# Graph layers on one core: edge tables by chunks of 128, sums and counts of the attention loop in one product, one-hots by per-partition comparisons

**Trace summary.** The page is one execution under the profiler, slowest core; times in us unless marked ns, Lnnn a source line. Parts: engine busy times, 40 slices in busy tenths (PEclk is TensorE's granted clock), DMA queues, the critical chain, the costliest instruction groups (busy, mean ns, idle before and its releaser), DMA issues. The chain is left out here.

```text
span 3545.7 us, 59651 instructions
## 1 busy us (share of the span) xinstructions
PE 2925.5 (83%) x11648; PEld 1495.4 (42%) x11649; DVE 2381.9 (67%) x4592; ACT 1625.2 (46%) x6212; POOL 1870.1 (53%) x1929
## 2 busy tenths in 40 slices
PE   4987777767777774999999999999999999999860
PEld 2442222222222221788874444444444444444410
DVE  4643333333333334555548999999999999999976
ACT  2530000000000001222228999999999999999830
POOL 1017777777777772111116555555555555555376
PEclk9997777787777776999999999999999999999985
DMA  2447777777777773344439898898988888898648
GB/s 88 146 143 207 207 207 207 207 208 207 208 208 208 207 207 120 135 149 149 148 132 334 311 312 307 311 314 309 310 310 309 310 307 311 311 310 309 232 139 284
DMA packets 263475, 828.03 MB, mean 234 GB/s; under 512 B 35237, under 2 KB 35239, under 8 KB 263402
## 3 DMA queue, kind: packets, MB, share of 16 engines
q0 software_dynamic: 197504, 693.22, 60.3%
q1 hardware_dynamic: 58910, 121.60, 10.2%
q10 hardware_dynamic: 7020, 12.80, 0.9%
HBM read 750.45 MB, written 77.83 MB: 234 GB/s over the span
## 5 line engine op out<-in xcount | busy, mean ns | idle before, releaser
L1064 POOL DMA_INDIRECT kv<-kv_d,src_t x880 | 827.7, 941 | 677.3 <-PE psw L1204 509.9
L822 POOL DMA_INDIRECT rows<-y_d,src_t x880 | 844.5, 960 | 485.1 <-issue 246.4
L1085 ACT ACTIVATE kv<-kv,wgt 128x64 f32<-128x64 f32 x4400 | 1096.9, 334 | 0.0
L1201 PE MATMUL psa<-kv,hot 128*128 128x512 f32 x1760 | 863.6, 613 | 29.1 <-ACT kv L1085 27.9
L909 PE MATMUL pss<-rows,hot 128*128 128x512 f16 x1760 | 564.0, 452 | 270.8 <-DMA rows<-y_d,src_t 248.2
L1110 DVE TENSOR_TENSOR kv<-kv,ps_q 128x1024 f32<-128x1024 f32 x440 | 533.0, 1211 | 35.5 <-PE ps_q L1185 20.0
L1123 DVE TENSOR_REDUCE score<-kv 128x16 f32<-128x1024 f32 x440 | 531.2, 1207 | 0.0
L1007 ACT ACTIVATE var<-var 128x512 f32<-128x512 f32 x2 | 1.3, 629 | 1136.6 <-DVE var L994 1136.6
L1201 PEld LDWEIGHTS psa<-kv,hot 128*128 128x128 f32 x1760 | 303.9, 190 | 395.6 <-issue 386.2
L1185 PE MATMUL ps_q<-sums,hotT 128*128 x1760 | 453.9, 381 | 0.0
L843 DVE TENSOR_SCALAR rd<-psc 128x1 f32 (+1 forms) x49 | 7.7, 158 | 545.7 <-PE psc L911 545.7
(11 more groups left out here) (186 smaller groups left out, 3401.7 us busy)
## 6 DMA issues: line engine op xcount, KB each, us to landing
kv_d<-o_sb SPq DMA_DIRECT2D x49, 512.0 KB, 2.8
rows<-y_d,src_t POOLq DMA_INDIRECT x880, 3.7
kv<-kv_d,src_t POOLq DMA_INDIRECT x880, 5.3
y_d<-y SPq DMA_DIRECT2D x49, 256.0 KB, 2.0
x_d<-x_sb SPq DMA_DIRECT2D x49, 256.0 KB, 3.3
h_d<-h SPq DMA_DIRECT2D x49, 256.0 KB, 3.4
h1b<-h_d SPq DMA_DIRECT2D x49, 256.0 KB, 2.9
x1b<-x_d SPq DMA_DIRECT2D x49, 256.0 KB, 4.4
```

What stands on the lines that cost most here:

```text
L822: pool.indirect_dma_start(rows[:, u, g, :], None, y_d[0:N, :], bass.IndirectOffsetOnAxis(src_t[:, m:m + 1], 0)).then_inc(rows_in[u], 16)
L1064: pool.indirect_dma_start(kv[:, u, g, :], None, kv_d[0:N, :], bass.IndirectOffsetOnAxis(src_t[:, m:m + 1], 0)).then_inc(rows_in[u], 16)
L1085: last = nc.scalar.mul(v, v, wgt[:, u, g * HEADS + h:g * HEADS + h + 1])
L1201: nc.tensor.matmul(pss[:, ds(par, D)], hot[:, u, g, :].bitcast(F32), kv[:, u, g, D:2 * D], start=False, stop=(g == G - 1), skip_group_chec ...
```

**Starting point.**

| what | value |
|---|---|
| time, median of 3 runs | 3551.44 us (3551.43 to 3554.19) |
| profiled execution, its span | 3545.7 us, 59,651 instructions |
| busy: TensorE, VectorE, ScalarE, GpSimd | 2925.5, 2381.9, 1625.2, 1870.1 us |
| HBM read, written | 750.45 MB, 77.83 MB |

**Reference program.**

```python
h = relu(layernorm(x))
# layer 0
agg = segment_sum(h[src], dst, 6250)
deg = segment_sum(ones, dst, 6250)
o = relu(agg / maximum(deg, 1)[:, None] @ W_l.T + b_l + h @ W_r.T)
x = x + batchnorm(o) * gamma + beta
# layer 1
h = relu(layernorm(x))
Q, K, V = h @ Wq, h @ Wk, h @ Wv                       # 8 heads of 64
score = exp(clip(einsum('ehd,ehd->eh', K[src], Q[dst]) / 8, -5, 5))
wV = segment_sum(V[src] * score[..., None], dst, 6250)
Z  = segment_sum(score, dst, 6250)
h2 = h + wV / (Z + 1e-6)
x = x + batchnorm(h2) * bn_gamma + bn_beta
```

**Change tried.**

- Tables: one entry for each chunk of 128 edges instead of each group of 256. There are 782 + 48 chunks, a step takes two neighbouring ones (which may lie in different windows), and 832 chunks are 416 steps. The tables' rows have 896 entries instead of 512, filled by 14 gathers instead of 8.
- Both loops: the conditions that open a window (TensorE) and empty one (VectorE) are evaluated twice a step, once for each chunk. In `aggregate` each gather waits for its own chunk's buffer and has its own semaphore.
- `attend`: the exponentials are written into the last columns of the used-up keys, in front of the values, and one product of 4 + 256 columns gives counts and sums; there are two for each chunk. `parts` and its two operations are gone. The one-hots are plain float32, each made by one comparison with a per-partition operand. They are turned into the PSUM of `ps_q`, which has to wait for the multiplication that read it.
- `dense` stores keys and values of a node as two alternating halves.

```diff
-    GE = G * P
-    GROUPS = -(-E // GE)
+    GROUPS = -(-E // P)
-    ITERS = -(-(GROUPS + WINDOWS - 1) // U)
+    ITERS = -(-(GROUPS + WINDOWS - 1) // (G * U))
     STEPS = ITERS * U
-    TCH = -(-(STEPS + U) // P)
+    CHUNKS = STEPS * G
+    TCH = -(-(CHUNKS + U) // P)
...
# aggregate, gathers
-            pool.wait_ge(ps_made, s + 1)
             for g in range(G):
                 m = s * G + g
+                pool.wait_ge(ps_made, m + 1)
...
# attend, ScalarE
-    nc.scalar.copy(hotT[:, u % 2, :], ps_h[:, 0:G * P]).then_inc(copied, 1)
+    nc.scalar.copy(hotT[:, u % 2, :], ps_q[u % 2][:, 0:G * P]).then_inc(copied, 1)
...
-    nc.scalar.activation(wgt[:, u, :], score[:, u, :], ACT.Exp).then_inc(weighed, 1)
+    nc.scalar.activation(weights(u), score[:, u, :].rearrange("p (b h) -> p b h", h=HH), ACT.Exp).then_inc(weighed, 1)
     act.wait_ge(weighed, s + 1)
-    act.wait_ge(ps_made, s + U - 3)
-    nc.scalar.copy(parts[:, u % 4, :, 0, :], wgt[:, u, :].rearrange("p (g h) -> p g h", g=G)).then_inc(high, 1)
...
# attend, VectorE
-    nc.vector.tensor_tensor(hot[:, u, :, :], lane[:, :].unsqueeze(1).to_broadcast([P, G, P]),
-                            rel_t[:, ds(s * G, G)].unsqueeze(2).to_broadcast([P, G, P]),
-                            ALU.is_equal).then_inc(hot_made, 1)
+    for g in range(G):
+        last = nc.vector.tensor_scalar(hot[:, u, g, :], lane[:, :], rel_t[:, ds(s * G + g, 1)], None, ALU.is_equal)
+    last.then_inc(hot_made, 1)
...
-    dve.wait_ge(high, s + 1)
-    nc.vector.tensor_tensor(parts[:, u % 4, :, 1, :], wgt[:, u, :].rearrange("p (g h) -> p g h", g=G),
-                            parts[:, u % 4, :, 0, :].bitcast(F32), ALU.subtract).then_inc(by_dve, 1)
...
+    def flush_if(m, new):
+        with dve.If(new):
+            ...
+            dve.wait_ge(ps_made, m + G * U)
+            alone(dve)
+            flush(at, par)
     def flush_ended(s, i, u):
+        first_m = s * G - 1
...
+        new = load_values(mybir.EngineType.DVE, new_t, first_m, G, 1)
+        for g in range(G):
+            flush_if(first_m + g, new[g])
...
# attend, TensorE: turn
-    pe.wait_ge(copied, s + 1)
+    pe.wait_ge(multiplied, s + 1)
     for g in range(G):
-        last = nc.tensor.transpose(ps_h[:, g * P:(g + 1) * P], hot[:, u, g, :].bitcast(F32), ident[:, :])
+        last = nc.tensor.transpose(ps_q[u % 2][:, g * P:(g + 1) * P], hot[:, u, g, :], ident[:, :])
...
# attend, TensorE: total
     for g in range(G):
-        nc.tensor.matmul(pss[:, ds(par, D)], hot[:, u, g, :].bitcast(F32), kv[:, u, g, D:2 * D],
-                         start=False, stop=(g == G - 1), skip_group_check=True)
-    for g in range(G):
-        last = nc.tensor.matmul(psc[:, 0:2 * HEADS], hot[:, u, g, :], parts[:, u % 4, g, :, :].rearrange("p t h -> p (t h)"),
-                                start=False, stop=(g == G - 1), skip_group_check=True)
-    last.then_inc(ps_made, 1)
+        with pe.If(new[g]):
+            ...
+        if g == 0:
+            pe.wait_ge(by_act, s + 1)
+            pe.wait_ge(by_dve, s + 1)
+        for a in range(2):
+            last = nc.tensor.matmul(acc[:, ds(par[g] * 2 + a * D, ACC)], hot[:, u, g, :],
+                                    blocks(u)[:, 2 * g + a, HALF - HH:2 * HALF],
+                                    start=False, stop=True, skip_group_check=True)
+        last.then_inc(ps_made, 1)
```

More of the change, by code:

```diff
@@ L40, in build @@
     G = 2
-    GE = G * P
-    GROUPS = -(-E // GE)
+    GROUPS = -(-E // P)
     U = 8
-    H = 2
-    ITERS = -(-(GROUPS + WINDOWS - 1) // U)
+    ITERS = -(-(GROUPS + WINDOWS - 1) // (G * U))
     STEPS = ITERS * U
-    TCH = -(-(STEPS + U) // P)
+    CHUNKS = STEPS * G
+    TCH = -(-(CHUNKS + U) // P)
     TS = TCH * P
-    TAIL = (GROUPS + 1) * GE - E
+    TAIL = (GROUPS + 1) * P - E
+    HALF = D // 2
+    HH = HEADS // 2
+    ACC = HH + HALF
     OUTSIDE = 1 << 14
@@ L53, in build @@
     FOURS = WINDOWS // NB
-    assert WINDOWS * WIDTH < 1 << 15 and N <= OUTSIDE and WINDOWS == 2 * PAIRS + 1 == NB * FOURS + 1 and TS <= 512 and GROUPS <= 512 and D == 512
-    src_pad = nc.dram_tensor("src_pad", (GROUPS + 1, GE), I32).ap()
-    dst_pad = nc.dram_tensor("dst_pad", (GROUPS + 1, GE), I32).ap()
+    assert WINDOWS * WIDTH < 1 << 15 and N <= OUTSIDE and WINDOWS == 2 * PAIRS + 1 == NB * FOURS + 1 and TS <= 1024 and GROUPS <= 1024 and D == 512 and HALF + HH <= 512
+    src_pad = nc.dram_tensor("src_pad", (GROUPS + 1, P), I32).ap()
+    dst_pad = nc.dram_tensor("dst_pad", (GROUPS + 1, P), I32).ap()
     y_d = nc.dram_tensor("y_d", (WINDOWS * P, 2 * D), F16).ap()
@@ L78, in build @@
         sums = sb(life, "sums", [P, WINDOWS * WIDTH])
-        src_t = sb(life, "src_t", [P, TS * G], I32)
-        rel_t = sb(life, "rel_t", [P, TS * G])
+        src_t = sb(life, "src_t", [P, TS], I32)
+        rel_t = sb(life, "rel_t", [P, TS])
         col_t = sb(life, "col_t", [1, TS], I16)
@@ L124, in prepare @@
                 win_col = sb(ctx, "win_col", [P, TCH])
[L125 to L129, removed]
+                eidx = sb(ctx, "eidx", [P, 2, TCH, P], I32)
+                rel = sb(ctx, "rel", [P, TCH, P])
+                idf = sb(ctx, "idf", [P, TCH, P])
+                ps_f = pb(ctx, "ps_f", [P, 1024])
+                ps_b = pb(ctx, "ps_b", [P, 1024])
                 ps_c = pb(ctx, "ps_c", [P, 512])
@@ L182, in _ @@
                         pe.wait_ge(first_f, 1)
-                        nc.tensor.matmul(ps_f[:, 0:GROUPS], ones[0:1, :], first[0:1, :], start=True, stop=True).then_inc(first_b, 1)
+                        for at in range(0, GROUPS, 512):
+                            n = min(512, GROUPS - at)
+                            last = nc.tensor.matmul(ps_f[:, at:at + n], ones[0:1, :], first[0:1, at:at + n], start=True, stop=True)
+                        last.then_inc(first_b, 1)
                         pe.wait_ge(counted, 1)
-                        nc.tensor.matmul(ps_b[:, 0:TS], ones[0:WINDOWS - 1, :], passed[0:WINDOWS - 1, :],
-                                         start=True, stop=True).then_inc(summed_b, 1)
+                        for at in range(0, TS, 512):
+                            n = min(512, TS - at)
+                            last = nc.tensor.matmul(ps_b[:, at:at + n], ones[0:WINDOWS - 1, :], passed[0:WINDOWS - 1, at:at + n],
+                                                    start=True, stop=True)
+                        last.then_inc(summed_b, 1)
                         pe.wait_ge(table_row, 1)
@@ L192, in _ @@
                         last.then_inc(cols_ps, 1)
-                        for n, (table, c) in enumerate((t, c) for t in range(2) for c in range(TCH)):
-                            if n < TCH:
-                                pe.wait_ge(masked, c + 1)
+                        for n, (table, c0) in enumerate((t, c) for t in range(2) for c in range(0, TCH, 4)):
+                            if table == 0:
+                                pe.wait_ge(masked, min(c0 + 4, TCH))
                             if n >= 2:
                                 pe.wait_ge(stored, n - 1)
-                            given = (rel, idf)[table][:, c, :]
-                            for g in range(G):
-                                last = nc.tensor.transpose(ps_t[n % 2][:, g * P:(g + 1) * P],
-                                                           given[:, g * P:(g + 1) * P], ident[:, :])
+                            for c in range(c0, min(c0 + 4, TCH)):
+                                last = nc.tensor.transpose(ps_t[n % 2][:, (c - c0) * P:(c - c0 + 1) * P],
+                                                           (rel, idf)[table][:, c, :], ident[:, :])
                             last.then_inc(turned, 1)
@@ L244, in _ @@
                             nc.vector.tensor_copy(idf[:, c, :], eidx[:, 0, c, :]).then_inc(masked, 1)
-                        for n, (table, c) in enumerate((t, c) for t in range(2) for c in range(TCH)):
+                        for n, (table, c0) in enumerate((t, c) for t in range(2) for c in range(0, TCH, 4)):
                             dve.wait_ge(turned, n + 1)
-                            to = (rel_t, src_t)[table][:, c * P * G:(c + 1) * P * G]
-                            nc.vector.tensor_copy(to.rearrange("p (s g) -> p g s", g=G),
-                                                  ps_t[n % 2][:, 0:GE].rearrange("p (g s) -> p g s", g=G)).then_inc(stored, 1)
+                            wide = (min(c0 + 4, TCH) - c0) * P
+                            nc.vector.tensor_copy((rel_t, src_t)[table][:, c0 * P:c0 * P + wide], ps_t[n % 2][:, 0:wide]).then_inc(stored, 1)
         def dense(A_bc, C_bc):
@@ L806, in aggregate @@
                 psz = pb(ctx, "psz", [P, 2 * D])
-                rows_in = sems("rows_in", U)
+                rows_in = [sems(f"rows_in{u}_", G) for u in range(U)]
                 hot_made, ps_made, flushed, flushing, zeroed = (
@@ L877, in _ @@
                                 one_hot(i, u)
```

(105 more changed lines are left out.)

58 lines of the change are left out of this document (26 added, 32 removed).

**Effect.** Run time went up by 15.7%.

The kernel takes 4109.52 us (4100.53 to 4118.43) instead of 3551.43 us: 1.157 times as long, 95% interval 1.155 to 1.159.

| stretch | before, us | after, us | difference |
|---|---|---|---|
| to the first gather of aggregation | 246.3 | 261.8 | +15.5 |
| first to last gather of aggregation | 1111.3 (880) | 1204.9 (832) | +93.6 |
| from there to the first reduction of attention | 511.8 | 527.6 | +15.8 |
| first to last reduction of attention | 1486.1 (440 steps) | 1919.7 (416 steps) | +433.6 |

A forecast was written before the change was run, and what follows sets the result against it. It took GpSimd's gathers to bound aggregation and VectorE attention, with TensorE close behind. From 3551 us, -60 - 80 - 33 + 10 + 12 = -151 us gave 3400 us, range 3340 to 3475.

The forecast's parts named there:

- 24 steps fewer: Both loops: 24 of 440 steps go; attention loses 24 x 3.33 = 80 us, aggregation 48 gathers, 60 us.
- TensorE was to stay just behind VectorE: Attention step: TensorE loses two small products, 0.69 us recorded and mostly overlapped; halved products have nearly the same columns.
- second condition on VectorE: VectorE in attention: has 1.46 us of reduction and comparison to hide under; 10 us charged for what shows.
- Aggregation was to get 60 us shorter: Aggregation loop: GpSimd sets the pace with gathers 1.25 us apart; 48 fewer save 60 us.
- The removed subtraction: VectorE in attention: the subtraction for `parts` goes, 0.08 us a step, 416 x 0.08 = 33 us.
- the two comparisons: VectorE in attention: two comparisons should cost about the 0.33 us of the single one.
- Preparation: Before the loops: six more gathers, 7.5 us, and longer table rows, about 12 us added.
- The other side: Slower if second condition and register loads do not hide, or weight loads stall TensorE: about 3598 us, chance 0.05.
- the short weight loads: TensorE in attention: eight short weight loads might stall it; an alternative cause of the slower case, 3.75 us a step.

**Why the prediction was wrong.**

The forecast was 3400 us, from 3551; the kernel takes 4110 us. The main cause is the control work of two windows a step on the sequencers, the part of an engine that loads registers, computes addresses, branches and waits; it is not the arithmetic. In attention, which lost 434 us, it acted in two ways of about equal size: TensorE's sequencer became the limit of every ordinary step (3.9 us instead of 3.22), and VectorE's grown loop body was fetched again at each turn (220 us). In aggregation, which lost 94 us, TensorE's sequencer became the limit too.

- **24 steps fewer were to give 80 us in attention and 60 us in aggregation.** The count held, 416 steps for 440, but it was multiplied by the old price of a step. Attention steps rose from 3.385 to 4.626 us in the mean.
- **TensorE was to stay just behind VectorE, since the halved products have nearly the same columns.** This is the step that failed. The products do run nearly as fast: eight halves take 1.85 us until the next work starts. But the sequencer that feeds them does more, and the forecast, which charged the second condition on VectorE alone, put this at nothing: three second values at 0.235 us, five more address computations at about 0.125 us, a second branch at 0.26 us, 1.6 us in all. Before, it stood free for about 0.75 us of a 3.22 us step, waiting for the scaled values. 3.22 - 0.75 + 1.6 is 4.07 us, less 0.1 us for a wait that was dropped, an estimate of 3.97 us; 3.93 us was measured, with no wait left at that place. With one address column for both chunks the step fell to 3.5 to 3.65 us. With that, one condition instead of two and PSUM of their own for the turned one-hots it fell to 3.20 us, with the products still halved (256 columns instead of 260, the counts left out to make room), and attention took 1457 us. These kernels have six steps in a loop body instead of eight, which alone gives the 3.93 us and 1700 us.
- **The second condition on VectorE was to hide under 1.46 us, with 10 us showing.** Inside a body it does hide: VectorE's steps that wait for nobody are 3.24 us. What was missed is the length of the code: VectorE's loop body of attention grew from 174 to 277 rows of the program, and at a turn VectorE stood 4.8 us without a wait. TensorE's clock fell behind such a stop: after idle times of 2.2 and 1.2 us its eight products took 3.58 us from 2926.13 us on, instead of 2.02, most of them at the lower level (1.2 GHz), and from 2100 to 3350 us the granted clock was 0.93 in the mean, against 1.00 with six steps in a body. With six steps in a body these stops and the code packets disappeared, and attention fell from 1920 to 1700 us. The Trainium skill ("Runtime: NRT & Kernel Launch", section "Instruction fetch mechanics") says that a taken branch to code outside the part that is held stops the engine until it is fetched; the trace agrees, with 109 packets in 800 us against 3.
- **Aggregation was to get 60 us shorter by 48 gathers.** It got 94 us longer. GpSimd's 1.25 us held, but GpSimd no longer sets the pace: TensorE's sequencer does, as in attention. From one step's load of `par_t` to the next it takes 2.59 us (median) where no window opens and 5.05 us where one does, while two gathers take 2.50 us. 368 x 2.59 + 48 x 5.05 is 1195 us, and the loop took 1204.9 us. Its pauses of over 0.12 us between neighbouring records are 6 us of 1145 us; before they were 234 us of 1051. Before, TensorE waited for gathered rows; now it waits behind "issue", or for one-hots that its sequencer finds made when it gets to them. The waits from 400 to 1300 us (us in total, times, longest us), first before the change, then after it, and last the loads of three steps after it:

```profile
PE pss L909 <- DMA rows<-y_d,src_t: 199.1, 194, 1.9
```

```profile
PE pss L912 <- issue: 138.7, 139, 1.9
PE pss L912 <- DVE hot L831: 73.5, 71, 1.9
```

```profile
L919 PEldq TENSOR_LOAD <-par_t x3: 520/521/521, 999.9 to 1005.1; - x3
```

VectorE, whose body went from 258 to 473 rows, stops at the turn here too, from 1015.4 to 1018.4 us in the records below, but TensorE hardly waited for it. These stops are the likely next limit: with one condition instead of two the sequencer's step fell to 2.10 us, and the loop still took 1194.6 us, since TensorE's sequencer then stood 120 us of the 900 us from 400 to 1300 us in pauses of over 0.3 us, and 117 us of it ended just as VectorE finished a one-hot. A kernel with both cures, a shorter step and a body that is not fetched, was not tried in this loop.

```profile
L875 DVEq COMPARE_BRANCH  x1: 56/56/56, 1015.4 to 1015.4; - x1
L875 DVEq FUSED_REGOPS  x1: 74/74/74, 1018.4 to 1018.4; - x1
```

- **The removed subtraction (33 us) and the two comparisons.** Right in kind: where nothing else holds it, a step is 3.196 us against 3.225, a gain of 0.03 us instead of 0.08, since two comparisons start 0.38 us before the next operation and not 0.33.
- **Preparation, 12 us.** 15.5 us. The stretch between the loops grew by another 15.8 us, which was not forecast: TensorE, now behind the gathers, summed the last rows 21.8 us after the last gather instead of 6.3 us, and from there on the stretch is as long as before.
- **The other side** was named with the right first half, "the second condition and register loads do not hide", and priced at 3.75 us a step, 3598 us in all, but held for unlikely (0.05). Its step was nearly right (3.91 us measured); its price lacked the fetches, and it still took aggregation to be 60 us shorter. Register loads alone do hide: put into the kernel before, three a step left it at 3547.6 us, since they filled most of the free time. Its other half, the short weight loads, does not show: the step of 3.20 us has all eight.
- **The shared PSUM** was not mentioned. Alone in the kernel before it costs 54 us; in the changed kernel it lies hidden behind the sequencer, since undoing it there gave nothing back.

**What to carry to other kernels.**

Before splitting work into finer pieces inside a loop with registers and conditions, add up the sequencer's own records for each engine and step, and its free time, in every loop, as one does for the data path: an engine's gap behind "issue" is where it shows, and a wait can be put down to another engine's work that was long done. Count the rows of the loop body on each engine as well, and look at the instruction queue's packets and the first operation after a loop turn. A flag that guards rare work costs less when it is loaded and tested once for the whole step, here 0.5 us of a step's dispatch in aggregation; how much of that comes back depends on what limits next (25 us in attention, 10 us in aggregation).

**What the runs showed of the hardware.**

- A load of one table value into a register took 0.285 us of the sequencer, of two 0.52 us; a branch 0.2 us on TensorE and 0.06 us on VectorE; an address from a register took 0.046 us, with 0.12 us from one start to the next.
- Fetches at a loop turn stopped VectorE for 3.0 us (aggregation) and 4.8 us (attention) in the rows shown; in the aggregation loop before, without them, 0.25 us lay between the same two records (median). In attention a body of 277 rows was fetched at each turn and one of 302 rows was not, so the length alone does not decide; what does, the runs do not show.
- A resource with slack hides a cost until the slack is used: 0.7 us of loads a step were free in one kernel, and in another, without slack, 0.48 us less of the same kind of work gave 0.3 to 0.4 us back.
